# Cross-attention on one core: a written-out order of TensorE's steps, divided projection pieces, two queues for the first operands, and the flag behind the first maxima

**Profile.** The page is one execution under the profiler, slowest core; times in us unless marked ns, Lnnn a source line. Parts: engine busy times, 40 slices in busy tenths (PEclk is TensorE's granted clock), DMA queues, the critical chain, the costliest instruction groups (busy, mean ns, idle before and its releaser), DMA issues. The chain is left out here.

```text
span 1235.9 us, 29499 instructions
## 1 busy us (share of the span) xinstructions
PE 1102.0 (89%) x10984; PEld 343.6 (28%) x10984; DVE 1009.4 (82%) x2199; ACT 982.3 (79%) x1834; POOL 260.7 (21%) x437
## 2 busy tenths in 40 slices
PE   3508999999999999899999999999999999999996
PEld 1102332233223332233222332233322332232232
DVE  4909799987998789886999879987899869989921
ACT  1436788987998788787888879887888878888994
POOL 5000140031401330013401323013400314013000
PEclk8558999999999999999999999999999999999998
DMA  5972005220253104420152202530043202322000
GB/s 182 319 275 46 7 13 174 70 61 8 62 149 76 33 10 107 137 58 17 35 158 65 60 8 68 157 81 16 11 140 104 56 16 60 89 56 59 2 2 10
DMA packets 57216, 94.42 MB, mean 76 GB/s; under 512 B 10536, under 2 KB 44336, under 8 KB 56048
## 3 DMA queue, kind: packets, MB, share of 16 engines
q1 hardware_dynamic: 52720, 77.93, 23.9%
q10 hardware_dynamic: 2304, 14.17, 3.0%
q0 software_dynamic: 2048, 0.42, 0.2%
HBM read 57.71 MB, written 2.10 MB: 48 GB/s over the span
## 5 line engine op out<-in xcount | busy, mean ns | idle before, releaser
L837 DVE CUSTOM_DVE_ANT_1 masked<-PM,mask_sb 128x802 bf16<-128x802 f32 x1024 | 967.2, 989 | 136.2 <-PE PM L524 115.9
L769 ACT ACTIVATE probs<-PX 128x512 f32<-128x512 f32 (+1 forms) x1664 | 891.1, 596 | 123.3 <-PE PX L553 113.1
L561 PE MATMUL PO<-probs,v_op 128*32 128x256 f32 x6656 | 533.0, 392 | 16.0 <-ACT o_sb L736 15.9
L524 PE MATMUL PM<-k_op,q_op 48*128 48x401 bf16 x2048 | 364.2, 344 | 69.3 <-DVE peaks L837 40.4
L553 PE MATMUL PX<-q_op,k_op 51*128 51x512 bf16 (+1 forms) x1664 | 337.9, 387 | 1.3 <-DMA q_op<-max_rows 1.3
L561 PEld LDWEIGHTS PO<-probs,v_op 128*32 128x32 f32 x6656 | 132.2, 108 | 272.7 <-issue 140.9
L524 PEld LDWEIGHTS PM<-k_op,q_op 48*128 48x128 bf16 x2048 | 102.8, 94 | 242.4 <-DVE peaks L837 197.1
L553 PEld LDWEIGHTS PX<-q_op,k_op 51*128 51x128 bf16 (+1 forms) x1664 | 89.6, 94 | 271.7 <-ACT probs L769 241.3
L837 DVE DVE_READ_ACCUMULATOR2_ANT peaks<- 128x1 f32 x1024 | 85.2, 83 | 0.0
L955 POOL TENSOR_TENSOR att<-oq_sb,recip 128x128 f32<-128x128 f32 x32 | 13.0, 406 | 337.7 <-DVE recip L876 337.7
L925 POOL CAST max_part<-neg_max 128x16 bf16<-128x16 f32 x32 | 6.4, 199 | 342.6 <-DVE neg_max L847 342.6
(11 more groups left out here) (69 smaller groups left out, 362.5 us busy)
## 6 DMA issues: line engine op xcount, KB each, us to landing
mask_sb<-in_maskN SPq DMA_DIRECT2D x16, 800.5 KB, 5.3
probs<-in_mask_flat ACTq DMA_DIRECT2D x8, 1601.0 KB, 9.0
k_op<-k_op SPq DMA_DIRECT2D x64, 150.1 KB
ctxT_sb<-in_ctxT SPq DMA_DIRECT2D x24, 400.0 KB, 6.9
maskT_sb<-in_maskT SPq DMA_DIRECT2D x8, 896.0 KB, 6.1
q_op<-q_op SPq DMA_DIRECT2D x64, 96.0 KB
maskT_sb<-in_maskT SPq DMA_DIRECT2D x8, 640.0 KB
k_op<-k_part SPq DMA_DIRECT2D x64, 75.0 KB
```

What stands on the lines that cost most here:

```text
L524: last = nc.tensor.matmul(PM[mod][:, h, 0:MB + 1], lhsT=q_op[p][u][TILE * h:TILE * h + PAD, col:col + P], rhs=k_op[p][u][TILE * h:TILE * h ...
L561: last = nc.tensor.matmul(PO[32 * j:32 * j + VW, a:a + L], lhsT=v_op[p][0:n, st, j % 2, :], rhs=probs[0:n, ring, j, a:a + L], start=st == ...
L769: nc.scalar.activation(probs[0:n, (ST * p + st) % PRING, half * 2 + u, :], bank[0:n, :], ACT.Exp).then_inc(px_taken, 1)
L837: nc.vector.tensor_tensor_reduce(out=masked[:, mod], in0=PM[mod][:, :, 0:MB + 1], in1=twice, scale=1.0, scalar=LOWEST, op0=ALU.add, op1=AL ...
```

**Starting point.**

| what | before |
|---|---|
| time, median of 3 runs | 1246.97 us (1244.32 to 1250.66) |
| time of the profiled execution | 1237.81 us |
| span of the profiled execution | 1235.9 us |
| TensorE matmul busy | 1102.0 us (89%) |
| VectorE busy | 1009.4 us (82%) |
| ScalarE busy | 982.3 us (79%) |
| GpSimd busy | 260.7 us (21%) |
| maxima, VectorE, 1024 chunks | 967.2 us, 989 ns of one |
| exponentials, ScalarE, 1664 chunks | 891.1 us, 596 ns of one |

**Task.**

```python
H, NH, KVH, HD, GROUPS, EPS = 256, 32, 8, 8, 4, 1e-06
# x (8, 256, 256), ctx (8, 1601, 256), mask (8, 1, 256, 1601), all float32
q = x @ Wq + bq
k = ctx @ Wk + bk
v = ctx @ Wv + bv
q = q.reshape(b, l, KVH, GROUPS, HD).transpose(0, 2, 3, 1, 4)
k = k.reshape(b, s, KVH, HD).transpose(0, 2, 1, 3)
v = v.reshape(b, s, KVH, HD).transpose(0, 2, 1, 3)
scores = jnp.einsum('bkgld,bksd->bkgls', q, k) / jnp.sqrt(HD) + mask[:, :, None]
attn = jax.nn.softmax(scores, axis=-1)
out = jnp.einsum('bkgls,bksd->bkgld', attn, v)
out = out.transpose(0, 3, 1, 2, 4).reshape(b, l, H) @ Wo + bo
y = out + x
return (y - mean(y)) * rsqrt(var(y) + EPS) * gamma + beta
```

**Modification.** The class Slot no longer works its list out by a rule; it reads it from four strings, one for each kind of slot. E and M are as above, A and B are the two halves of the product with the values, O is OT, T the turn of the maxima, Q and V as above, k and K the two matmuls of one KV piece, a is AT, w and W the two halves of WO. The M steps of a slot number 37, 29, 28 and 34 in the slots of pairs 1, 2, 3 and 0, where the rule had 32 each. A and B run over the slots' boundaries by their own counters. The first k operands are loaded straight into both of their places, half of them by ScalarE's queue; the second copy of the first q operands goes by ScalarE's queue; the mask's second half is loaded by GpSimd's queue; the scan goes in 16 pieces through a ring of 5 instead of 8 through 2; and GpSimd splits and places the maxima of pair 0 ahead of raising the flag.

```diff
-TURN = 5
-FIRST_LEAD = 8
 FIRST_TURN = 3
 FIRST_LOADS = 18 * 16
 LOADS = FIRST_LOADS + 4 * 16
+FIRST_Q = 12 * 16
+FIRST_LESS = 8 * 16
+SCANS = 16
+SCAN = LT * S * B // SCANS
+SCAN_RING = 5
...
+ORDER = {
+    1: "EEkKMEEMBAQMEEMBQMEEAMEEMBEEMAEEMOAMEEMkKMEEMBEEMAEEMBEEMBMEEAMEEMkKMEEMBEEMkKMEEMAAMEEBMEEMBEEMAEEMBVTMEEMAEEMBEEMAEEMBVMEEMAAM",
+    2: "EEEMBBEMEEMABMEEEMAOMEEMAEEBMEEBMEMEEAMEEAMEEBMEEBMEEMAEEMAEEMAEEMBEEMEBMEEBTMEEMEABMEEAMEEBMEEMAEMEEBMEEAME",
+    3: "EAMEEMBEEAMEEMBBMEEEMAOMEEMAEEBMEEAMEEMBEEAMEEBMEEMAEEMBEEMAEEBMEEMAEEMBEEMAEEMBEEAMEEBTMEEMBEEMAEEMBEEMAEEMA",
+    0: "EMEEMBEEMBEEMAEEMBMEEMEAMEEAMEEMBEEMAEEMOBMEEMBEEMAEEMBEEMAaMEEMABMwWMEEMBEEAMEEBMEEAMEEMBAEEMBTMEEAMEEBMEEAMEEMAEEBMM",
+}
+A_LAG, B_LAG = 1, 2
...
-        peaks = [[("M", 1, k)] for k in range(lead, MCH)] if turn else []
-        peaks += [[("M", 2, k)] if peak else [] for k in range(LEAD)] if turn else []
-        if turn:
-            peaks[MCH - lead + TURN].insert(0, ("T",))
...
-        for st in range(ST):
-            for n, (half, u) in enumerate(((0, 0), (0, 1), (1, 0), (1, 1))):
-                self.steps.append(("E", st, half, u))
-                if n in (1, 3):
-                    more, done = peaks_until(2 * st + min(n, 2), st)
-                    self.steps += more
-                if n == 1 and st > 1:
-                    self.steps.append(("PVB", st - 2))
-                elif n == 1 and follows:
-                    self.steps.append(("ENDB", ST - 2 + st))
-                    self.steps += [("POEVAC",)] if st == 1 else []
-            if finish:
-                self.steps += {4: [("AT",)], 6: [("WO",)]}.get(st, [])
-            if st == 2 and follows:
-                self.steps.append(("OT",))
-            if st > 0:
-                self.steps.append(("PVA", st - 1))
-            elif follows:
-                self.steps.append(("ENDA", ST - 1))
-            if project:
-                self.steps += [("Q", 0), ("Q", 1), ("KV", 0), ("KV", 1), ("KV", 2), ("KV", 3), ("VT", 0), ("VT", 1)][st:st + 1]
-            more, done = peaks_until(2 * (st + 1), st + 1)
-            self.steps += more
...
+        for c in ORDER[p]:
+            if c == "E":
+                pair, rest = divmod(run.e, 4 * ST)
+                run.px_use[pair, rest // 4, rest // 2 % 2, rest % 2] = run.px
+                add("E", pair, rest // 4, rest // 2 % 2, rest % 2, use=run.px)
+                run.e += 1
+                run.px += 1
+            elif c == "M" and run.m < PAIRS * B * MCH:
+                run.pm_use[run.m] = run.pm
+                add("M", *divmod(run.m, MCH), use=run.pm)
+                run.m += 1
+                run.pm += 1
+            elif c == "A":
+                if run.a >= 0:
+                    add("PVA", *divmod(run.a, ST))
+                run.a += 1
+            elif c == "B":
+                if run.v >= 0:
+                    add("PVB", *divmod(run.v, ST))
+                    if run.v % ST == ST - 1:
+                        add("POEVAC", self.pair - 1)
+                run.v += 1
+            elif c == "T" and self.turn:
+                add("T", self.pair + 1, run.m < PAIRS * B * MCH, use=run.pm)
+            elif c == "O" and self.follows or c == "a" and self.finish:
+                add({"O": "OT", "a": "AT"}[c], use=run.px)
+                run.named[c, self.pair] = run.px
+                run.px += 1
+                if c == "O":
+                    later.append((run.m + 2, "RECIP"))
...
+            elif c == "k" and self.project or c == "w" and self.finish:
+                add({"k": "KV", "w": "WO"}[c], run.count[c] % 4 if c == "k" else 0, 0, use=run.px)
+            elif c == "K" and self.project or c == "W" and self.finish:
+                k = run.count["k"] % 4 if c == "K" else 0
+                run.count[c.lower()] += 1
+                add({"K": "KV", "W": "WO"}[c], k, 1, use=run.px)
+                run.named[(c, self.b, k) if c == "K" else (c, self.pair)] = run.px
+                run.px += 1
+                if c == "W":
+                    later.append((run.m + 4, "STATS"))
+            while later and (run.m >= later[0][0] or run.m == PAIRS * B * MCH):
+                add(later.pop(0)[1])
+        while later:
+            add(later.pop(0)[1])
...
+        self.a = sum(o.count("A") for o in body) - 3 * ST - A_LAG
+        self.v = sum(o.count("B") for o in body) - 3 * ST - B_LAG
+        self.lead = LEAD + sum(o.count("M") for o in body) - 3 * MCH
+        self.m = MCH + self.lead
...
+        def load_first_k(eng, u):
+            for row, _, n in reversed(TERM_GROUPS):
+                eng.wait_ge(k_split, 4 + PART_STEP[n - 1])
+                for tile in (0, TILE):
+                    eng.dma_start(k_op[0][u][tile + row:tile + row + n * HD, :], k_part[64 + u * HD:64 + (u + 1) * HD, 0:n, :])\
+                        .then_inc(slot_loaded[0], 16)
...
+            def load_first():
+                sp.wait_ge(pads_ready[0], 1)
+                for row, qpart, n in TERM_GROUPS:
+                    sp.wait_ge(q_split, PART_STEP[qpart])
+                    for u in range(2):
+                        for half in range(2):
+                            a = (half * KVH + u) * HD
+                            sp.dma_start(q_op[0][u][row:row + n * HD, half * HALF:(half + 1) * HALF],
+                                         q_part[a:a + HD, qpart:qpart + 1, :].to_broadcast([HD, n, HALF]))\
+                              .then_inc(q_first, 16)
+                load_first_k(sp, 0)
             load_x(0)
-            load_mask(0, 0)
-            load_mask(0, 1)
-            for p in range(2):
...
                 if p == 2 and s.peak:
+                    slot_free(s.pair - 2)
                     load_slot(b + 1, 0)
-                    sp.wait_ge(pm_taken, s.pm_of("M", 1, MCH // 2 - 1) + 1)
-                    load_mask(b + 1, 0)
+                    sp.wait_ge(pm_taken, run.pm_use[MCH * (s.pair + 1) + MCH // 2 - 1] + 1)
+                    load_mask(b + 1)
                     slot_free(s.pair - 1)
                     load_slot(b + 1, 1)
                 if p == 2:
                     sp.wait_ge(ln_step, LN_STEPS * (b + 1))
                     load_res(b)
-                if p == 2 and s.peak:
-                    sp.wait_ge(pm_taken, s.pm_of("M", 1, MCH - 1) + 1)
-                    load_mask(b + 1, 1)
+                if p == 2 and b + 2 < B:
+                    sp.wait_ge(k_split, 8 * (b + 2))
+                    go(sp)
+                    load_x(b + 2)
...
-            def project_kv(b, c, bank, use):
-                px_free(use)
-                pe.wait_ge(ctx_loaded[c], 16 * (b + 1))
+            def project_kv(b, c, kt, bank, use):
+                if kt == 0:
+                    px_free(use)
+                    pe.wait_ge(ctx_loaded[c], 16 * (b + 1))
                 n = MB if c < 3 else MB + 1
-                for kt in range(KT):
-                    last = nc.tensor.matmul(bank[:, 0:n], lhsT=wkv_sb[:, kt, :],
-                                            rhs=ctxT_sb[:, kt, c * MB:c * MB + n], start=kt == 0, stop=kt == KT - 1)
-                last.then_inc(px_ready, 1)
+                last = nc.tensor.matmul(bank[:, 0:n], lhsT=wkv_sb[:, kt, :],
+                                        rhs=ctxT_sb[:, kt, c * MB:c * MB + n], start=kt == 0, stop=kt == KT - 1)
+                if kt == KT - 1:
+                    last.then_inc(px_ready, 1)
...
+                for kt in range(KT):
+                    last = nc.tensor.matmul(bank[:, lt * D:(lt + 1) * D], lhsT=attT[:, lt, kt, :],
+                                            rhs=wo_sb[:, kt, :], start=kt == 0, stop=kt == KT - 1)
+                if lt == LT - 1:
...
             def scan_load(n):
-                if n >= 2:
-                    act.wait_ge(abs_done, n - 1)
-                act.dma_start(scan_place(n), mask_flat[:, n * SCAN:(n + 1) * SCAN]).then_inc(scan_loaded[n % 2], 16)
+                if n >= SCAN_RING:
+                    act.wait_ge(abs_done, n - SCAN_RING + 1)
+                act.dma_start(scan_place(n), mask_flat[:, n * SCAN:(n + 1) * SCAN]).then_inc(scan_loaded[n % SCAN_RING], 16)
...
-            act.wait_ge(slot_loaded[0], LOADS)
-            scan_load(0)
-            scan_load(1)
-            for n in range(B):
+            load_first_k(act, 1)
+            act.wait_ge(q_first, FIRST_Q)
+            go(act)
+            for u in range(2):
+                act.dma_start(q_op[0][u][TILE:TILE + TERMS, :], q_op[0][u][0:TERMS, :]).then_inc(slot_loaded[0], 16)
+            for n in range(SCAN_RING):
+                scan_load(n)
+            for n in range(SCANS):
                 scan(n)
-                if n + 2 < B:
-                    scan_load(n + 2)
-            act.wait_ge(abs_done, B)
+                if n + SCAN_RING < SCANS:
+                    scan_load(n + SCAN_RING)
+            act.wait_ge(abs_done, SCANS)
...
```

(155 more changed lines are left out.)

111 lines of the change are left out of this document (42 added, 69 removed).

**Effect.** The edit saved 5.7% of the run time.

| what | before | after |
|---|---|---|
| time, median | 1248.82 us (4 runs, 1244.32 to 1253.46) | 1177.86 us (4 runs, 1177.03 to 1178.88) |
| ratio | | 0.9432, 95% interval 0.9393 to 0.947 |
| span of the profiled execution | 1235.9 us | 1175.2 us |
| first exponential | 97.18 us | 84.22 us |
| first result taken out of PO | 135.27 us | 132.8 us |

The kernel is 71 us faster by the medians and 61 us by the two profiled executions. The profiled one of before, 1237.81 us, was quicker than any of its timed ones, so some 10 us of the difference stand in no trace. A slot is measured here from one copy of PO (the finished product, taken out by ScalarE) to the next; a round is the 134.0 or 142.6 us in which the same kind of slot comes again.

The account below looks back on a forecast made before the run. It took the mask scan to set the head, and TensorE, VectorE and ScalarE to be nearly full in the slots. Gains of 12 us in the head and 10 us in the slots made 22 us, so 1225 us, range 1206 to 1239.

Parts of the forecast that it names:

- what the written order gains in the slots: In the 32 slots: less idle time at seams and behind long KV pieces, 1.4 us a round, 10 us in all.
- TensorE, full in both, keeps its work: In full slots and the projection slot, TensorE, busy 33.57 of 35 us and 33.74, keeps its work despite moved M steps.
- Idle time behind the long KV pieces: In the slots: idle time there and at the seams is gained, together 1.4 us per round of four slots.
- Evens VectorE's load: Five M steps move into the projection slot, three and four leave full slots; VectorE stood at 24.75 against 33.30 us.
- The head gains 12 us: Before the first exponential, a 97 us stretch set by the mask scan, three terms together save 12 us.
- Behind the scan: In the head: placing pair 0's maxima ahead of the flag saves about 6 of the 14.5 us after the scan.
- the 7.9 us of the flag stay: In the head: GpSimd's delay from raising the flag at 83.09 us to going on at 90.94 us remains.
- the earlier start of the scan: In the head: first operands without their second hop let the mask scan start 3 to 5 us earlier.
- the deeper ring of the scan: In the head: little speed, DMA engines being full at 397 GB/s, but a shorter last piece, 1 to 2 us.
- The way to a slower time: Slots: uneven order adds PX and PM waits, 1 us in each of 32, head's gain lost: 1267 us; slower 0.06.

**Why the prediction was wrong.**

The direction was right and the size was not: 1225 us in a range of 1206 to 1239, against 1177.86 us measured.

**The main cause.** The gain is in the rounds of four slots, 142.6 us before and 134.0 us after: 59 us over the seven rounds, of 61 us between the two profiled executions. It is waiting time of TensorE. By the times from the start of one of its steps to the start of the next, 12.3 us of a round were waits before and 4.3 after, while the rest stays at 130 us. With the order set back to an even spread, and the new numbers of M steps and the new loads kept, the kernel took 1223.9 us, so the places of the steps inside a slot alone are worth 46 us. They took 3.7 us a round out of the waits of M steps behind an E pair, for a buffer of PM, and 2.2 us out of the waits of products, nearly all of it that of the first one of a pair for the copy of PO; about 1 us more is shorter usual work. The places need the new loads: with the new order and the old loads in the slots the kernel took 1215.2 us, with the old order and the new loads 1287.4 us, with both old 1232.9 us, with both new 1177.9 us.

**The term that was mis-sized: what the written order gains in the slots.** I put it at 1.4 us a round, 10 us in all; it was 8.6 us a round, 59 us in all. The failed step was "TensorE, full in both, keeps its work". I read 33.57 busy microseconds of 35 as a full engine. The work was indeed kept, but the engine wasn't full: the same row leaves 1.43 us idle in 35, and in a whole round before TensorE stood idle 6.7 us of 142.6 (after 1.5 of 134.0). I gave 1.4 us a round for that and didn't add it up. On top of it come waits that the busy table hides, since a matmul's recorded duration runs on past the point where the next could start: an M step that started 0.52 us behind an E pair instead of 0.23 shows 0.14 us of idle time and not 0.29. Read by starts, 9% of a round was waiting. VectorE at 33.30 of 35 and ScalarE at 31.76 were a sign of the same: three engines so near one another may be waiting for one another, and not each be the bound of the stretch.

**"Idle time behind the long KV pieces."** I divided the pieces in two to gain it, but there is nothing to gain that way: wherever they stand in the strings, k and K, and w and W, are side by side, so the pieces are divided in the code and whole in the order. The slot with the projections did get 2.9 us shorter (40.3 to 37.4 us), with five more M steps in it; which of the moves gave that, no run here shows.

**"Evens VectorE's load."** I expected the moved M steps to do this. The new numbers, in an even spread, with T earlier and with the new loads, bring the round only from 142.6 to 140.8 us. I named the move as the means and gave nothing for where the steps stand; it is the other way round.

**The head gains 12 us.** At the first exponential it gained 13.0 (97.18 to 84.22 us), but the near match is luck, as the terms were not those I added, and the gain did not last. I had three. Behind the scan I expected 6 us, since "the 7.9 us of the flag stay"; it was 12.1 (14.5 to 2.4 us), as those 7.9 us don't belong to the flag. From PARTITION_ALL_REDUCE to the first score it takes 1.4 us (82.24 to 83.60), and before, too, GpSimd's first cast ran right behind the reduction, at 83.38 us, and the pause came only after it. With the maxima placed ahead that pause falls into slot 0, where TensorE stands 6.49 us and the granted clock is then half up to 123.8 us. For the earlier start of the scan, by direct loads of the first operands, I put 3 to 5 us; it was 1.3. The scan's first load, at 30.01 us, goes out right behind ScalarE's own loads of operands, which take its queue from 22.51 us on. The first M step came later, at 36.33 us for 31.37, with SyncE's first q copy at 16.16 us for 10.74; why that one came later stays open. For the deeper ring of the scan I put 1 to 2 us; the scan took 51.8 us from its first load to its end, before 51.3, so it gained nothing. At the first copy of PO 2.5 us of the 13.0 are left. With the flag raised first again the first exponential came 12.75 us later and the kernel took 1182.4 us, 4.5 us more: that is what the move is worth.

**The way to a slower time** that I named, waits for PX and PM because of an uneven order, was the right mechanism for PM with the wrong sign: it was the even rule that made TensorE wait, and the uneven one took a part of that away. A second danger, loads that come too late for an order that asks for them earlier, I didn't name; with the new order and the old loads the kernel was 37 us slower than with both new.

The Trainium skill, in "TensorEngine Tiling (Array Packing)", section "Key Properties", says that changing the tiling mode drains TensorE. The traces agree in kind: a product behind a product starts after 0.46 us and anything else after 0.57, and M goes to E in 0.18 but to a product in 0.27. That the changed kernel has 95 visits to the product in a round instead of 104 follows from its paired letters, but its usual work by starts is only 0.5 us shorter. With seven pairs of neighbouring products pulled apart again the kernel took 1199.0 us, 21 us more: by starts 0.7 us a round is work and 2.2 us a round is waits.

**What to carry to other kernels.**

Where three engines share one list of steps and each is near 90% busy, don't read the busy share of TensorE as a bound. Add its idle time up over a whole round first (here 6.7 us); then measure from start to start, and take what stands above the usual length of each kind of pair as waiting (here 12.3 us). With two buffers, look at the time from a producer's start to that of the second one behind it (here never under 1.54 us): an extra step belongs behind a gap, not into an even grid that is already nearly full. An order and its loads are one design: try them together, since here the new order alone gained 18 us of the 55 that both gained, and the new loads alone lost 54.

**What the runs showed of the hardware that was not expected.**

GpSimd paused at the second instruction after PARTITION_ALL_REDUCE (the reduction over partitions that makes the flag) in all eight traces, for 6.75 to 7.51 us: 7.31 us before, 7.46 us after the change and 6.75 us with the flag first. It stood never ahead of the first cast behind the reduction but always behind it, after the change too, where that cast came only 27 us later. The Trainium skill has in "GPSIMD Engine Reference", section "2.1 Instruction dispatch", a load of code of approximately 6 us at the first call to a freshly loaded kernel, with no visible instruction in the profile. The pauses here are a little longer than that; whether they are such a load, of the ordinary operations after the reduction, no run here shows.

In stalls of 2.7 us (for the maxima) and 3.2 us (for the mask) TensorE fell to the lower of its two clocks, a granted 0.5, and stayed there for 10.2 and 6.9 us. With the old order and the new loads, as with the new order and the old loads, this came back in each round. In the changed kernel no round has it. An estimate from these numbers: 6.9 us at half clock lose 3.4 us, with the 3.2 us of the stall 6.7, and the slot was 6.3 us longer; 10.2 us lose 5.1, with 2.7 us 7.8, and the round was 7.6 us longer than with the old order and the old loads.
